# TensorE transposes the probabilities ahead of the projection half tile instead of behind it

### What is the reference?

```python
def _layernorm(x, axis=-1, eps=1e-5):
    m = jnp.mean(x, axis=axis, keepdims=True)
    v = jnp.var(x, axis=axis, keepdims=True)
    return (x - m) / jnp.sqrt(v + eps)

# inputs: x (1, 16384, 2048) f32; wq, wo (2048, 2048), wk, wv (2048, 512) f32;
# w_gate, w_up (2048, 8192), w_down (8192, 2048) int8 with scales
def attn(x, ln_w, wq, wk, wv, wo):
    H, KH, HD, W = (16, 4, 128, 512)
    B, S, _ = x.shape
    nb = S // W
    xn = x * jax.lax.rsqrt(jnp.mean(x * x, axis=-1, keepdims=True) + EPS) * ln_w
    q = (xn @ wq).reshape(B, S, H, HD)
    k = (xn @ wk).reshape(B, S, KH, HD)
    v = (xn @ wv).reshape(B, S, KH, HD)
    q = _rotate(q, cos, sin)
    k = _rotate(k, cos, sin)
    ...
    scores = jnp.einsum('bhnqd,bhnkd->bhnqk', qb, kb) * scale
    qi = jnp.arange(W)[:, None]
    kj = jnp.arange(2 * W)[None, :]
    delta = W + qi - kj
    band = (delta >= 0) & (delta <= W)
    ...
    attn = jax.nn.softmax(scores, axis=-1)
    out = jnp.einsum('bhnqk,bhnkd->bhnqd', attn, vb)
    return out.transpose(0, 2, 3, 1, 4).reshape(B, S, H * HD) @ wo

def ffn(x, w_gate, w_up, w_down, s_gate, s_up, s_down):
    gate = jax.nn.silu(_qmatmul(x, w_gate, s_gate))
    up = _qmatmul(x, w_up, s_up)
    return _qmatmul(gate * up, w_down, s_down)

xn = _layernorm(x, axis=-1)
x = x + attn(xn, ...) * silu(ffn(xn, ...))
```

### Which lines change?

The half tile of step n moves from between the scores and the transposes to between the transposes and the product with V. The other engines' lists are the same, and so is every semaphore wait. In the steps behind n = 255 that have two halves, the first one also moves behind the transposes.

```diff
             halves = HALVES[n]
             if n < NS:
                 scores(n)
-            for t, half in halves[:1]:
-                tile_half(t, half)
             if 0 <= n - 3 < NS:
                 p_transpose(n - 3)
-            for t, half in halves[1:]:
+            for t, half in halves:
                 tile_half(t, half)
             if 0 <= n - 4 < NS:
                 attn_v(n - 4)
```

### What does the profiler show before the change?

One profiled execution on the slowest core, in us unless ns is written; L12 is line 12 of the kernel. 1 busy time (PEld: TensorE's weight loads), 2 busy tenths in 40 slices (PEclk: granted clock), 3 DMA queues, 4 the chain that ended last, 5 costly groups with the idle time before them and its releaser, 6 DMA issues.

```text
span 3327.7 us, 54563 instructions; the slowest of 8 cores (3312.4 to 3327.7 us)
## 1 busy us (share of the span) xinstructions
PE 3188.1 (96%) x17536; PEld 1576.6 (47%) x17536; DVE 2281.3 (69%) x3406; ACT 944.6 (28%) x1690; POOL 574.6 (17%) x501
## 2 busy tenths in 40 slices
PE   4988889999999999999999999999999999999997
PEld 3545555555544444444444444444444444444443
DVE  5498757666666765676676667788656766766777
ACT  4577768766311111110111011022111101101111
POOL 3433212111000000003002201223100030021025
PEclk9999999999999999999999999999999999999999
DMA  8454455235462232225224325766422252243257
GB/s 243 109 112 112 101 126 127 59 68 117 123 180 89 89 116 100 89 89 190 89 89 134 140 83 163 248 257 253 165 102 89 80 187 89 89 152 127 89 189 279
DMA packets 119201, 443.70 MB, mean 133 GB/s; under 512 B 57872, under 2 KB 62224, under 8 KB 69648
## 3 DMA queue, kind: packets, MB, share of 16 engines
q0 software_dynamic: 33552, 243.32, 24.1%
q1 hardware_dynamic: 85376, 196.90, 18.4%
HBM read 285.02 MB, written 83.89 MB: 111 GB/s over the span
## 4 chain that ended last, share of the span: by engine, by line
PE 86%; DMA 4%; issue 3%; DVE 3%; ACT 3%; POOL 1%; ACTq 0%; DVEq 0%; SPq 0%; POOLq 0%
PE bk L707 70%; PE pj L615 9%; PE ptp L650 2%; PE pv L668 1%; DMA xn2T<-x 1%; PE scw L634 1%; DMA acc<-acc_scr 1%; ACT p L1288 1%; PE pj L606 1%; DVE sc L914 1%; DMA s_scr<-srow 1%; PE pje L615 1%; DMA ropesb<-ropes 1%; PE pje L606 1%; ACT qsw L1267 0%
## 5 line engine op out<-in xcount | busy, mean ns | idle before, releaser
L707 PE MATMUL bk<-xb,wqd 128*128 128x512 bf16 x3072 | 704.5, 379 | 0.0
L1366 ACT ACTIVATE dh<-bk 128x512 f32<-128x512 f32 x200 | 119.3, 597 | 1331.2 <-PE bk L707 1331.2
L707 PE MATMUL bk<-xb,wp 128*128 128x512 bf16 x2048 | 483.8, 379 | 0.0
L707 PEld LDWEIGHTS bk<-xb,wqd 128*128 128x128 bf16 x3072 | 300.6, 98 | 362.4
L707 PE MATMUL bk<-xb,wr 128*128 128x512 bf16 x2048 | 464.2, 379 | 0.0
L615 PE MATMUL pj<-xn2T,wring 128*128 128x512 bf16 x1728 | 416.8, 386 | 21.0 <-DVE t L886 12.5
L707 PE MATMUL bk<-fb,wqd 128*128 128x512 bf16 x1536 | 354.2, 380 | 7.2 <-DVE acc L1088 7.2
L707 PEld LDWEIGHTS bk<-xb,wp 128*128 128x128 bf16 x2048 | 200.4, 98 | 241.6
L707 PEld LDWEIGHTS bk<-xb,wr 128*128 128x128 bf16 x2048 | 200.4, 98 | 241.7
L1732 POOL DMA_DIRECT2D wr<-wgu x128 | 68.6, 536 | 1311.7 <-PE bk L707 1291.2
L914 DVE TENSOR_REDUCE sc<-scw 128x1 f32<-128x640 f32 x256 | 209.4, 818 | 89.2 <-PE scw L640 88.7
(11 more groups left out here) (120 smaller groups left out, 3695.9 us busy)
## 6 DMA issues: line engine op xcount, KB each, us to landing
wr<-wgu POOLq DMA_DIRECT2D x128, 1024.0 KB, 5.0
wr<-wd POOLq DMA_DIRECT2D x64, 1024.0 KB, 5.4
acc_scr<-acc SPq DMA_DIRECT2D x32, 1024.0 KB, 4.9
acc<-acc_scr SPq DMA_DIRECT2D x32, 1024.0 KB, 8.8
wring<-wq POOLq DMA_DIRECT2D x16, 1024.0 KB, 10.1
y<-acc SPq DMA_DIRECT2D x16, 1024.0 KB, 4.9
x<-x SPq DMA_DIRECT2D x14, 1024.0 KB, 7.7
xn_scr<-xn SPq DMA_DIRECT2D x16, 512.0 KB, 5.2
```

Of the source, the lines that this page charges most:

```text
L707: ins = pe.matmul(ps[:], left[:, k, :], right(u, blk, k), start=(start and k == 0), stop=(k == 7), skip_group_check=True)
L1366: s.activation(dh[u % 3][:, 0, :], x_bank(u)[:], AF.Copy, bias=0.0, scale=1.0).then_inc(x1_done, 1)
```

### What were the times without the change?

| | |
|---|---|
| time, median of 3 runs | 3351.07 us (3333.58 to 3870.8) |
| profiled execution, its own time | 3329.24 us |
| its span, slowest core (core 0) | 3327.7 us; cores 3312.4 to 3327.7 us |
| TensorE matmul busy | 3188.1 us (96%) |
| VectorE busy | 2281.3 us (69%) |
| ScalarE busy | 944.6 us (28%) |
| GpSimd busy | 574.6 us (17%) |
| mean granted TensorE clock of core 0 | 0.991 |
| attention stage, 184 to 880 us: busy | TensorE 629.6, VectorE 488.3, ScalarE 486.5 us of 696 |
| behind it, 1000 to 1200 us: busy | TensorE 200.0, VectorE 140.6, ScalarE 33.4 us of 200 |

### What was expected?

It took TensorE's waits in the attention steps as all that could change: 14.0 + 12.1 = 26 us, 20 counted, so 3329 - 20 gives about 3310 us. It predicted 3312 us, 8 in 10 between 3294 and 3342.

### Faster or slower?

New time over old: 0.9954, so close to no change.

The changed kernel takes 3317.79 us (median of 7 runs, the lowest 3315.16). Against the kernel before the ratio is 0.9954, with a 95% interval of 0.9936 to 0.9972: about 0.46%, or 15 us, faster.

The account below looks back on a forecast made before the run.

Parts of the forecast that it names:

- That only TensorE's waits change, and only in the attention stage: In the 256 attention steps, about 184 to 880 us, only TensorE's waits change; the gapless feed-forward stage behind is not touched.
- That only waits can change, since TensorE's work is the same: In the attention steps TensorE does the same work in either order, so only its waits can change; no separate size given.
- That the exponential can start right behind its row maximum, and the waits for exponential and head nearly go: In a half-tile step the exponential comes up to 1.65 us earlier; waits of 14.0 + 12.1 = 26 us nearly go.
- The 6 us that were not counted: Of 26 us of exponential and head waits only 20 counted, since normalising new rows keeps VectorE filled in the first half.
- That the wait for the single transposed buffer stays, because the same work lies between two groups of transposes: In the attention stage TensorE's 12.5 us wait for the eviction of the transposes stays, with equal work between their groups.
- That the normalised probabilities are early enough: At the transposes the normalised probabilities are two steps old, so their lead suffices; no size given.
- That nothing is added: Over the whole kernel the change adds nothing, so 3329 - 20 gives about 3310 us.
- The strongest way to the other side: Late head eviction delays transposed eviction; next transposes wait 0.3 us in 256 steps, 77 us, 3406 us; slower by over 2%: 0.03.

### Why was the prediction right in direction and too large in size?

**That only TensorE's waits change, and only in the attention stage: right.** From the last head eviction to the end the kernels take 2445.2 and 2443.9 us. All but about 1 us of the difference arises in the stage.

**That only waits can change, since TensorE's work is the same: nearly right.** In the 18.1 us that the stretch from the 3rd to the 58th head became shorter in the mean, 13.0 are waits; the table below has the rest.

**That the exponential can start right behind its row maximum, and the waits for exponential and head nearly go: right in kind, a little less than counted.** In a step with a half tile the exponential starts 0.15 us behind the row maximum's end, 1.65 us before. TensorE's wait for the exponential fell from 15.0 to 7.5 us and that for the head eviction from 15.1 to 5.3 us (means over the cores), 17.3 us together, of the 20 that were counted. ScalarE's idle time ahead of the transposes, which the move was to take away, fell from 129.9 to 66.9 us (means over the cores, 3rd to 58th head). The 6 us that were not counted were put down to VectorE being filled with the layer norm; with that work cut the waits left in the changed kernel fell, from 12.8 to 7.8 us, but the change was worth 19.0 us instead of 18.4, so this reason made next to no difference.

**That the wait for the single transposed buffer stays, because the same work lies between two groups of transposes: this step failed.** The wait for it, with the small one for the normalised probabilities, rose from 13.3 to 28.5 us and ate 15.2 of the 17.3 us. The work between two groups is the same in sum, but not at the same places. 44 of the 256 steps have no half tile, so one interval between two groups of transposes has none for each of them. Before, it ended at the transposes of the step without; now it ends one step later. In 18 of the 44 steps ScalarE then has the two evictions of a finished K or Q tile in its queue ahead of the eviction that TensorE waits for, and behind these 18 lie 20.8 of the changed kernel's 25.8 us of waits for that eviction (means over the cores). The timeline of one such place in the changed kernel (start us, us, engine, line):

```profile
369.41 0.80 ACT L1286 ACTIVATE p<-scw,sc 128x640 bf16<-128x640 f32 x1
...
369.62 0.44 PE L650 MATMUL ptp<-idn,p 128*128 128x128 bf16 x5
...
370.32 0.60 ACT L1265 ACTIVATE qsw<-pj 64x512 f32<-64x512 f32 x1
...
370.93 0.59 ACT L1266 ACTIVATE qsw<-pj 64x512 f32<-64x512 f32 x1
...
371.55 0.70 ACT L1293 ACTIVATE pt<-ptp 128x640 bf16<-128x640 bf16 x1
...
372.40 0.44 PE L650 MATMUL ptp<-idn,p 128*128 128x128 bf16 x5 [1.41 <-ACT pt L1293]
```

and of the kernel before, at the same steps:

```profile
372.10 0.44 PE L650 MATMUL ptp<-idn,p 128*128 128x128 bf16 x5
...
372.85 0.59 ACT L1267 ACTIVATE qsw<-pj 64x512 f32<-64x512 f32 x1
...
373.35 1.89 PE L615 MATMUL pj<-xn2T,wring 128*128 128x512 bf16 x8
373.45 0.59 ACT L1268 ACTIVATE qsw<-pj 64x512 f32<-64x512 f32 x1
...
374.07 0.70 ACT L1295 ACTIVATE pt<-ptp 128x640 bf16<-128x640 bf16 x1
...
375.07 0.44 PE L650 MATMUL ptp<-idn,p 128*128 128x128 bf16 x5
```

Before, the half tile of 1.89 us ran on TensorE while ScalarE did its two tile evictions and the transposed one, and the transposes at 375.07 waited for nothing. After the change TensorE has nothing to do there but the product with V and one group of scores, and stands for 1.41 us. With the tile evictions shortened from 512 to 64 columns the wait for the transposed buffer fell from 28.5 to 16.4 us in all, and at the 18 places from 20.8 to 8.3 us.

**That the normalised probabilities are early enough: all but once.** TensorE's wait for them rose from 1.0 to 2.7 us, a single wait in each kernel.

**The main cause of the size of the outcome: TensorE waits for ScalarE around the steps without a half tile, and the change renamed most of that waiting instead of removing it.** The sum of the waits for transposes, head and exponential was 43.4 us before and 41.3 us after, in 180 to 880 us, and 41.4 and 40.8 us of it lay in the 44 steps without a half tile or in the step right behind one (means over the cores). In the stretch from the 3rd to the 58th head alone it was 38.2 and 33.8 us. Putting the half tile ahead again in the steps behind those without one took the wait for the transposes down to 12.2 us and brought the other two back; the sum was 41.2 us and the stage 4.7 us longer than in the changed kernel. Letting ScalarE evict the transposes ahead of the tiles gave 44.4 us, and took nearly all of the change's gain away (ratio 0.9987). Of what was tried only less work brought the sum well down: with shorter tile evictions it was 32.3 us in the changed kernel and 35.4 in the one before, with VectorE's layer norm cut 33.4 and 35.4. A good order isn't given by itself either: the kernel before with the transposed eviction ahead of the tile evictions waited 70.6 us and was 1.9% slower.

**What was gained comes in good part from where the sum had no term.** The stretch from the 3rd to the 58th head, 18.4 us shorter by the cores' medians and 18.1 by their means, comes near the 20 us that were counted, but by other terms. Means over the cores, us:

| 3rd to 58th head | before | after | less |
|---|---|---|---|
| waits for transposes, head, exponential and normalised probabilities | 38.2 | 33.8 | 4.4 |
| short waits for VectorE's cosine product (8 of them before) | 5.8 | 0.0 | 5.8 |
| the long wait for that product, once | 8.4 | 7.2 | 1.2 |
| wait for the output weights | 2.8 | 0.9 | 1.9 |
| other waits | 0.6 | 0.9 | -0.3 |
| all waits over 0.15 us | 55.8 | 42.8 | 13.0 |
| the rest of TensorE's time | 549.0 | 543.9 | 5.1 |

The short waits for the cosine product went because the tile evictions that it waits for come earlier: with ScalarE's tile evictions put behind the transposed eviction, and TensorE's order left as changed, they were back at 4.3 us. The long one has another cause. VectorE stands there for the load of a rope table; before (core 0) and after (core 1), from the timelines:

```profile
468.44 0.69 DVE L886 TENSOR_TENSOR t<-pj,ropecb 128x512 f32<-128x512 f32 x1 [12.79 <-DMA ropesb<-ropes]
```

```profile
460.76 0.69 DVE L884 TENSOR_TENSOR t<-pj,ropecb 128x512 f32<-128x512 f32 x1 [11.09 <-DMA ropesb<-ropes]
```

Why this wait and that for the output weights became shorter is not shown. For the last line two terms can be estimated. The number of waits fell from 70 to 49. A group of five transposes shows as 0.44 us, but where nothing waits the next instruction starts 0.28 us after it, so a wait in between costs 0.16 us more than its row says; 21.6 fewer waits make 3.5 us. And the mean granted TensorE clock of the stretch was 0.988 instead of 0.985, worth up to 1.6 us of 544. Both are estimates from these rows; together they fill the 5.1 us, and no run took either away.

**That nothing is added: wrong by one stretch.** Between the 58th and the 59th head eviction 5.7 us were given back: an output tile's copy waits for an earlier store, which took 27.8 us to land on the slowest core while its median was 3.0. Between kernels, the earlier they come to this stretch, the longer it takes, on the whole: the kernel before came to it at 810 us and took 13.2 us, the changed one 793 and 18.9, the changed one with short tile evictions 781 and 21.9, and the slowest kernel (before, with ScalarE's other order) 882 and 10.7. But the time of arrival alone doesn't decide it. The kernel before with short tile evictions came at 793 us like the changed one and took 15.8 us, and the changed one with the layer norm cut came at 778 us and took 17.4. Within one execution it is the other way round: in the changed kernel the four cores that came first, at 788 to 790 us, took 12.3 to 16.0 us, and those that came at 795 to 797 us took 21.8 to 22.7 us. DMA is busy there (the 16 engines near 100% from 780 to 810 us on core 1, with four loads of 1 MB issued beside the stores), so transfers are the likely reason; no run altered them, and the cause stays open.

**The strongest way to the other side**, that the head eviction, waiting for a later product, delays the transposed eviction and the next transposes in each step, came true in a part only: ScalarE did evict the transposes late, but 35 times and not in each of 256 steps, and for 26.1 us where 77 were reckoned with (slowest core). What stood ahead of that eviction in the long waits were the tile evictions, as the run with short ones shows, and not the head eviction; the place was the steps behind those without a half tile, and not every step.

**The size as given.** 20 us were taken off the profiled execution of 3329 us, which gives 3309 or, rounded, 3310; the forecast was 3312, without a word on the other 2. The kernel became 0.46% or 15 us faster by the ratio, 12.2 us by the cores' medians of the profiled executions, and its time, 3317.79 us, is 6 us over the forecast. That the size came so near is in part luck: the 20 us of the sum were meant for exponential and head, 15.2 of the 17.3 us gained there came back as waits for the transposed buffer, and waits with no term in the sum made up for them. From the median before, 3351.07 us, 3312 reads as a gain of 1.2%, from the profiled execution as one of 0.5%: the sum should have said which share it expected.

### What carries over to other kernels?

When a piece of TensorE's work is moved across another, list every interval between two uses of the single buffer that it used to cover, above all around the steps in which the piece is missing, and look up what stands in the other engine's queue there. Before counting a wait as gained, add up all waits for the same engine over the stretch: if the steps in which they fall stay the same, a new order may only rename the waits, as it did here, where of what was tried only less work took them away. Look up what a wait ends on, too: a wait for an engine that itself waits for a transfer is not that engine's. A gain ahead of a stretch with heavy transfers may be given back there in part, so follow marks through the whole stage and not only the waits that were aimed at.

### What did the runs show of the hardware?

VectorE's normalisation of the probabilities takes 0.39 us where no multiplication of GpSimd meets it, and longer where one does, 1.30 us in these rows. The changed kernel, core 1:

```profile
237.73 1.27 POOL L1713 TENSOR_TENSOR qsw<-qsw,ropesb 128x512 f32<-128x512 f32 x1 [8.33 <-ACT qsw L1266]
...
237.87 1.30 DVE L919 TENSOR_SCALAR p<-p,sc 128x640 bf16<-128x640 bf16 x1 [0.46 <-DVE sc L917]
```

It started 0.14 us behind GpSimd's instruction and ended 0.17 us behind its end (239.17 and 239.00). The Trainium skill, page "SBUF — State Buffer", section "Who interferes with whom", says that a VectorE instruction in a two-port mode and a GpSimd instruction share a pair of ports, and that whoever issues first has it for the whole instruction while the other is blocked. The row agrees with that; no run here took GpSimd's instruction away. One normalisation was held for longer, behind four multiplications of GpSimd that followed one another:

```profile
239.55 4.93 POOL L1703 TENSOR_TENSOR xn<-x,lnwb 128x512 bf16<-128x512 f32 x4
...
240.68 3.98 DVE L919 TENSOR_SCALAR p<-p,sc 128x640 bf16<-128x640 bf16 x1
```

It started during the first of the four, 0.09 us ahead of the second, and ended 0.19 us behind the last. So here to come first did not give it the ports after the first of them, against the page's rule. TensorE's one wait for normalised probabilities, 2.7 us, ends on it. The change made such meetings more frequent: 28 of the 256 normalisations started under a GpSimd multiplication before, 55 after (per core), and VectorE's time for them grew by 21 us.

No run here measures a second buffer for the transposes. All eight PSUM banks are taken, and the free columns lie in the banks of the scores, which VectorE reads while TensorE would write the transposes. By the Trainium skill, page "PSUM — Partial Sum Buffer", section "PSUM bank collisions raise a hardware error", two engines must not be in one bank of the same partitions at a time; no run here shows it.
